# Attention: splitting the queries head by head instead of once a batch

## What was changed

The queries' high parts are made head by head, four units ahead, and their low parts three units ahead, one 128x128 piece in each unit; ahead of the loop four and three pieces are made. TensorE waits for the piece of its unit, in every unit, where it waited once a batch. GpSimd copies the row indices of the next batch's values in the second unit of a batch instead of the fifth; the wait for the value buffer stays in the fifth.

```diff
+        Q_AHEAD, QL_AHEAD = 4, 3
...
+                    if h == 1 and not early(n, HK) and exists(n, HK):
+                        cache.take_rows(pool, i * 2 + (1 + s), 1 - s)
                     if h == V_FROM and not early(n, HK) and exists(n, HK):
-
-                        if u < HK:
-                            pool.wait_ge(mixed, i * TURN)
-                            cache.take_rows(pool, i * 2 + 1, 1)
-                        else:
-                            pool.wait_ge(mixed, i * TURN + HK)
-                            cache.take_rows(pool, i * 2 + 2, 0)
+                        pool.wait_ge(mixed, i * TURN + s * HK)
...
-                def high_queries(b, s, i):
-
-                    act.wait_ge(qk_in[s], (i + 1) * 32)
-                    if not early(b, 2):
-                        act.wait_ge(scored, (b - 1) * HK)
-                    nc.scalar.activation(qh[s], qk[s][:], ACT.Copy).then_inc(q_high, 1)
+                def high_queries(n, s, h, i):
+
+                    if h == 0:
+                        act.wait_ge(qk_in[s], (i + 1) * 32)
+                    if not early(n, TURN):
+                        act.wait_ge(scored, n - (TURN - 1))
+                    queries = slice(h * G, (h + 1) * G)
+                    nc.scalar.activation(qh[s][:, queries], qk[s][:, queries], ACT.Copy).then_inc(q_high, 1)
...
-                    if h == 2 and exists(n, HK):
-                        high_queries(i * 2 + (s + 1), 1 - s, i + s)
-
-                high_queries(0, 0, 0)
+                    if exists(n, Q_AHEAD):
+                        m, w, j = ahead(n, u, i, Q_AHEAD)
+                        high_queries(m, w // HK, w % HK, j)
+
+                for n in range(Q_AHEAD):
+                    high_queries(n, 0, n, 0)
...
-                def low_queries(b, s):
-
-                    dve.wait_ge(q_high, b + 1)
-                    nc.vector.tensor_tensor(ql[s], qk[s][:], f32(qh[s]), ALU.subtract).then_inc(q_low, 1)
+                def low_queries(n, s, h):
+
+                    dve.wait_ge(q_high, n + 1)
+                    queries = slice(h * G, (h + 1) * G)
+                    nc.vector.tensor_tensor(ql[s][:, queries], qk[s][:, queries], f32(qh[s][:, queries]), ALU.subtract).then_inc(q_low, 1)
...
-                    if next_batch and h == 3:
-                        low_queries(i * 2 + (s + 1), 1 - s)
+                    if exists(n, QL_AHEAD):
+                        m, w, j = ahead(n, u, i, QL_AHEAD)
+                        low_queries(m, w // HK, w % HK)
...
-                low_queries(0, 0)
+                for n in range(QL_AHEAD):
+                    low_queries(n, 0, n)
...
                     pe.wait_ge(low, n + 1)
-                    if h == 0:
-                        pe.wait_ge(q_low, i * 2 + s + 1)
+                    pe.wait_ge(q_low, n + 1)
```

## The program it belongs to

```python
B, S, HID = (4, 128, 512)          # of the original; here x is 32 x 32 x 512
D, HQ, HK = (128, 32, 8)
PAGES, PSIZE, NPP = (64, 32, 16)
...
kc = k_cache[block_table].reshape(bsz, L, HK, D)
vc = v_cache[block_table].reshape(bsz, L, HK, D)
k_all = jnp.concatenate([kc, k], axis=1)
v_all = jnp.concatenate([vc, v], axis=1)
...
rep = HQ // HK
k_all = jnp.repeat(k_all, rep, axis=2)
v_all = jnp.repeat(v_all, rep, axis=2)
scores = jnp.einsum('bqhd,bkhd->bhqk', q, k_all) * SCALE
scores = jnp.where(valid[:, None, None, :], scores, -1e+30)
probs = jax.nn.softmax(scores, axis=-1)
o = jnp.einsum('bhqk,bkhd->bqhd', probs, v_all)
```

## Where the time went without the edit

| | |
|---|---|
| time, median of 3 runs | 1836.33 us (1835.83 to 1836.49) |
| the profiled execution's own time; its span | 1835.8 us; 1834.1 us |
| busy in the whole span: TensorE, VectorE, ScalarE, GpSimd | 88%, 62%, 46%, 40% |
| 1000 to 1050 us (attention), busy: TensorE, VectorE, ScalarE, GpSimd | 48.65, 37.55, 41.97, 27.84 us |
| the same stretch: granted TensorE clock, DMA share, rate | 1.00, 0.87, 286 GB/s |
| high part of a unit's keys (L1243, ScalarE, 128x544), x256 | mean 0.654 us |
| low part of a unit's keys (L1302, VectorE, 128x544), x256 | mean 0.723 us, median 0.721, longest 1.029 |
| normalising a unit (L1209, GpSimd, 128x544), x256 | mean 0.841 us |
| TensorE idle ahead of L1385 in 900 to 1100 us, released by L1233 | 5.8 us, 20 times |

### Its profile

One profiled execution on the slowest core, in us unless ns is written; L12 is line 12 of the kernel. 1 busy time (PEld: TensorE's weight loads), 2 busy tenths in 40 slices (PEclk: granted clock), 3 DMA queues, 4 the chain that ended last, 5 costly groups with the idle time before them and its releaser, 6 DMA issues. The chain is left out here.

```text
span 1834.1 us, 33825 instructions
## 1 busy us (share of the span) xinstructions
PE 1620.9 (88%) x9858; PEld 1409.6 (77%) x9858; DVE 1138.3 (62%) x2729; ACT 851.9 (46%) x1804; POOL 732.5 (40%) x682
## 2 busy tenths in 40 slices
PE   0789895999999799999999999999699974769988
PEld 0768774888888599999999999999588852647767
DVE  7344443999995377777777777776345542644663
ACT  1021102455454388888888888887111122522110
POOL 1022113665564256556655665564232215640000
PEclk9999997999999899999999999999899987979999
DMA  3611064333443568887888788875444456920212
GB/s 109 208 46 46 25 212 164 110 120 115 126 127 133 178 208 267 281 275 253 272 280 276 249 268 279 278 254 179 144 138 143 138 197 223 355 92 1 69 51 92
DMA packets 222208, 320.02 MB, mean 174 GB/s; under 512 B 20707, under 2 KB 164739, under 8 KB 219844
## 3 DMA queue, kind: packets, MB, share of 16 engines
q1 hardware_dynamic: 201236, 244.02, 40.5%
q0 software_dynamic: 20912, 75.25, 12.3%
HBM read 265.11 MB, written 54.08 MB: 174 GB/s over the span
## 5 line engine op out<-in xcount | busy, mean ns | idle before, releaser
L1209 POOL TENSOR_SCALAR a_pn<-a_pr,a_rc 128x544 f32<-128x544 f32 x256 | 215.3, 841 | 254.3 <-DVE a_rc L1328 253.2
L1385 PE MATMUL a_oo<-a_ptm,a_vb 128*128 128x128 f32 x2048 | 275.5, 277 | 19.8 <-ACT a_ob L1233 19.8
L1385 PEld LDWEIGHTS a_oo<-a_ptm,a_vb 128*128 128x128 f32 x2048 | 251.8, 191 | 34.8 <-issue 33.3
L1258 ACT ACTIVATE a_pr<-a_sm,a_mx 128x544 f32<-128x544 f32 x256 | 191.8, 749 | 104.1 <-DVE a_mx L1319 102.5
L1319 DVE CUSTOM_DVE_ANT_0 a_sm<-a_sc,a_mask 128x544 f32<-128x544 f32 x256 | 184.8, 722 | 86.0 <-PE a_sc L116 85.7
L1302 DVE TENSOR_TENSOR a_kl<-a_kb,a_kh 128x544 fp32r<-128x544 f32 x256 | 185.0, 723 | 1.4 <-ACT a_kh L1243 0.2
L114 PE MATMUL a_sc<-a_kh,xh 128*128 128x256 f32 (+1 forms) x512 | 169.5, 331 | 10.7 <-DVE a_kl L1302 10.7
L114 PE MATMUL q_acc<-q_wh,xh 128*128 128x512 f32 x384 | 159.5, 415 | 9.7 <-POOL q_wl L895 9.3
L1243 ACT ACTIVATE a_kh<-a_kb 128x544 fp32r<-128x544 f32 x256 | 167.2, 654 | 0.0
L1091 POOL DMA_INDIRECT a_vb<-in_v_rows,a_vidx x128 | 147.6, 1153 | 25.6 <-issue 23.8
L1371 PE MATMUL a_tpm<-ident_sb,a_pn 128*128 128x128 f32 x1024 | 154.0, 273 | 1.1 <-DVE a_ptn L1285 1.0
(11 more groups left out here) (293 smaller groups left out, 3732.4 us busy)
## 6 DMA issues: line engine op xcount, KB each, us to landing
a_kb<-in_kT_pages SPq DMA_DIRECT2D x512, 128.0 KB, 4.6
qk_scr<-q_st SPq DMA_DIRECT2D x80, 256.0 KB, 2.3
gu_raw<-in_w_gu SPq DMA_DIRECT2D x33, 512.0 KB, 3.8
a_qk<-qk_scr SPq DMA_DIRECT2D x32, 512.0 KB, 6.9
o_scr<-a_ob SPq DMA_DIRECT2D x32, 512.0 KB, 4.2
wo_o<-o_scr SPq DMA_DIRECT2D x8, 2048.0 KB, 8.6
e_raw<-in_w_e SPq DMA_DIRECT2D x30, 512.0 KB, 5.9
q_raw<-in_w_qkv SPq DMA_DIRECT2D x12, 1024.0 KB, 5.4
```

The lines of the kernel that those rows point to most:

```text
L1209: nc.gpsimd.tensor_scalar(pn[v][:], pr[v][:], rc[:, v:v + 1], 1.0, ALU.mult, ALU.mult).then_inc(normed, 1)
L1258: nc.scalar.activation(pr[v][:], sm[v][:], ACT.Exp, bias=mx[:, v:v + 1], scale=-1.0, accum_out=den[:, v:v + 1]).then_inc(exped, 1)
L1385: nc.tensor.matmul(oo[:, v, :], vb[s][:, j, h * D:(h + 1) * D], ptm[u % 4][:, j, :], start=j == 0, stop=False)
```

## Forecast, written ahead of the run

TensorE was taken to set the pace, at 2.42 us in every unit. From about 1836 us before, 31 x 1.03 = 31.9 us go, without the start's half a microsecond: 1804.5 us, range 1800 to 1817.

## On the chip

Change in run time: -1.7%.

The changed kernel takes 1805.27 us (median of 4 runs, 1803.88 to 1805.93) against 1836.41 us before (1835.83 to 1838.83): a ratio of 0.9827, 95% interval 0.981 to 0.9844, or 31.1 us less. The profiled execution's span fell from 1834.1 to 1804.1 us.

A forecast was written before the change was run, and what follows sets the result against it.

The forecast's parts named there:

- The price: TensorE's attention stretch: two units a batch are 0.41 and 0.62 us too long; 31 x 1.03 = 31.9 us go.
- the half a microsecond that it allowed for the start: Ahead of the loop: four small splits instead of a whole one may give half a microsecond.
- The eighths: ScalarE and VectorE, each unit: 128-element pieces, 0.31 us each, fill about 0.2 to 0.25 of 0.38 and 0.42 us free.
- The way to the other side: VectorE's key subtraction 0.31 us longer in each unit as GpSimd normalises: 256 units give back 31 us, 1836 us.
- The row-index copy: GpSimd's copy of row indices, moved by the change: off the path before and after.
- The smaller risk: Key pages are wanted about 1 us sooner in each batch, and some could come late; no cost given.

## Looking back

### Why the prediction was right, and where a step of it missed

**The main cause.** The gain of 31.1 us (1836.41 to 1805.27) is the end of two delays in each batch. A whole-batch split held ScalarE for 1.056 us and VectorE, a unit later, for 1.202 us, when these engines had some 0.4 us free in a unit; the exponential came late, the move out of PSUM behind it too, and TensorE's next value product stood waiting. In the kernel before, ScalarE's split, with the exponential and the move out behind it, and VectorE's split, with mask-and-scale and the exponential that waits for it:

```profile
697.67 1.06 ACT L1250 ACTIVATE xh<-a_qk 128x1024 fp32r<-128x1024 f32 x1
698.63 0.74 ACT L1258 ACTIVATE a_pr<-a_sm,a_mx 128x544 f32<-128x544 f32 x1
...
699.36 0.26 ACT L1233 ACTIVATE a_ob<-a_oo 128x128 f32<-128x128 f32 x1
```
```profile
699.78 1.20 DVE L1307 TENSOR_TENSOR xh<-a_qk,xh 128x1024 fp32r<-128x1024 f32 x1
700.91 0.70 DVE L1319 CUSTOM_DVE_ANT_0 a_sm<-a_sc,a_mask 128x544 f32<-128x544 f32 x1
```
```profile
701.65 0.75 ACT L1258 ACTIVATE a_pr<-a_sm,a_mx 128x544 f32<-128x544 f32 x1 [1.00 <-DVE a_mx L1319]
```

TensorE's value products at the same time, the first undisturbed, the other two held up (brackets: idle before, what ended it):

```profile
696.88 0.30 PE L116 MATMUL a_sc<-a_kh,xh 128*128 128x288 f32 x1
697.01 1.05 PE L1385 MATMUL a_oo<-a_ptm,a_vb 128*128 128x128 f32 x8
...
699.76 1.13 PE L1385 MATMUL a_oo<-a_ptm,a_vb 128*128 128x128 f32 x8 [0.18 <-ACT a_ob L1233]
...
702.80 1.13 PE L1385 MATMUL a_oo<-a_ptm,a_vb 128*128 128x128 f32 x8 [0.40 <-ACT a_ob L1233]
```

GpSimd's normalisation was slower there too, 1.69 us instead of 0.72, but the transposes that need it had no idle time ahead of them in 900 to 1100 us, so it was not on the path. With ScalarE's split whole again and the rest changed, the kernel took 1816.93 us; with a burst put on VectorE in the changed kernel, which held it for 1.12 us at the place of the whole split, 1821.71 us. Each brought back one long unit a batch, 2.83 and 2.92 us against 2.42.

**The price was read from the pace, and held.** The prediction took 0.41 + 0.62 us from the distance between units, 31 times, 31.9 us; the half a microsecond that it allowed for the start is not in its 1804.5 us (1836.33 less 31.9 is 1804.4). In the trace the 30 batches in which both long units are seen gave back 30 x 1.04 = 31.3 us. The idle time that the page lists ahead of the value products, 19.8 us, would have been too small a price: each wait shows 0.18 or 0.40 us of idle time, but without a wait a value product begins some 0.17 us before the matmul ahead of it ends (at 697.01 us in the rows above, with the matmul ahead lasting to 697.18), and behind a wait the eight matmuls take 1.13 us instead of 1.05.

**The eighths fit, though the work grew.** Estimated at 0.31 us each from two sizes of the same operation, they took 0.304 us (ScalarE) and 0.270 us (VectorE). Idle time ahead of the exponential fell from 0.38 to 0.18 us and ahead of mask-and-scale from 0.42 to 0.21 us: the 0.2 to 0.25 us forecast for each. Eight small operations take 2.43 and 2.16 us for 1.056 and 1.202, and both engines became busier by 20 us in the whole span, and still TensorE got back to its pace of 2.42 us. The Trainium skill, "Perfetto Trace Analysis", section "Optimizing Scalar/DVE Operations", says that breaking up instructions may let work end sooner where these engines aren't saturated but cause bubbles on others; the trace agrees, with the 20 us of added work and 31 us of gain. The Trainium skill, "VectorE: DVE Perf Modes", section "The TRN2 errata", advises tiles of 512 elements or more, because a latency is paid with each instruction; the added work agrees with the reason, and here pieces of 128 elements gained 31.1 us all the same. Pieces of 512 were not run.

**The way to the other side did not come.** It was that GpSimd's normalisation, beginning at the same time as VectorE's eighth, would stretch VectorE's key subtraction by 0.31 us in each unit, for 1836 us. In the changed kernel that subtraction has the same median as before, 0.721 us, and 0.826 us as its longest, where 1.029 us was the longest before; GpSimd's normalisation took longer instead, 0.77 us in the mean for the 0.72 of an undisturbed unit before, and at the steady pace (900 to 945 us) GpSimd still waits 0.34 us or more for VectorE ahead of each normalisation.

**The row-index copy** was called off the path. Moved alone it left the kernel at 1835.94 us against 1835.87; put back into the changed kernel it left 1807.33 us, which the intervals do not set apart from the changed kernel.

**What missed.** The smaller risk named key pages that come late. No operation that reads them was held up by their transfer; it was the values, once. In one unit near the end (229 of 0 to 255) GpSimd stood for 2.63 us ahead of a gather, that gather and the ones behind it went out late, and TensorE waited, as this timeline of the changed kernel shows for GpSimd and then TensorE:

```profile
1191.20 1.56 POOL L1091 DMA_INDIRECT a_vb<-in_v_rows,a_vidx  x1 [2.63 <-issue]
```
```profile
1204.20 1.16 PE L1388 MATMUL a_oo<-a_ptm,a_vb 128*128 128x128 f32 x8 [1.83 <-DMA a_vb<-in_v_rows,a_vidx]
```

That unit of TensorE took 4.51 us, 2.1 us too long. The kernel before had the same stop in the same unit, 2.43 us, and the slack that its longer batches left hid it: there TensorE's weight load waited 0.4 us for the values of that batch, and the unit took 2.83 us like the others at its place. What GpSimd stood for is open; the profile names nothing that it waited for.

A second loss was put at nothing. Once in each pass of the loop (16 units) one interval is 2.71 us, where before it was mostly 2.59: 13 times 0.12 us, 1.6 us. It is the same chain. In the first unit of a pass mask-and-scale begins about 1.47 us after that unit's first score matmul, in the unit ahead of it 1.23 us (before: 1.36 and 1.22); the move out then begins 0.66 us into the next unit instead of 0.32, and the value product behind it is late. Why VectorE starts late in that unit is open. Two more units, once each, took 2.75 and 2.72 us instead of 2.42, another 0.6 us whose cause is open.

So the attention stretch, with 31.3 us from 30 batches and 1.4 us from the first, less these 4.3 us, became 28.6 us shorter as measured, where the prediction had 31.9. An earlier first score brought 0.6 us (from the first split to the first score 3.00 us before, 2.27 after) and what follows the stretch 0.8 us: 30.0 us between the two profiled executions. The medians lie 31.1 us apart, as the profiled execution was the fastest of its four for the kernel before. The mechanism held, but the closeness of 1804.5 us forecast to 1805.27 measured is in part luck: losses and gains that the prediction did not have partly cancel.

### What to carry to other kernels

When one engine sets the pace, look at the distance between the starts of its repeated work, unit by unit: the odd long units show where to look for the cause, and their excess, not the listed idle time, is the price. A rare long operation on a helper engine is dear when it is longer than that engine's free time in one unit; cut it until a piece fits that free time, even if the pieces cost twice as much in all. Each engine with such a burst is a delay of its own, so cut all of them, and expect the next smallest slack (here, one late gather) to appear once the pace has tightened.

### What the runs showed of the hardware

GpSimd's operations took longer beside VectorE's two-input subtractions. In the kernel before, these rows of GpSimd's and VectorE's timelines lie side by side:

```profile
904.53 1.69 POOL L1209 TENSOR_SCALAR a_pn<-a_pr,a_rc 128x544 f32<-128x544 f32 x1 [2.15 <-DVE a_rc L1328]
906.17 0.79 POOL L1085 COPY a_vidx<-vrow 128x4 int32 x1
907.57 0.72 POOL L1209 TENSOR_SCALAR a_pn<-a_pr,a_rc 128x544 f32<-128x544 f32 x1 [0.62 <-DVE a_rc L1328]
```
```profile
904.42 1.20 DVE L1307 TENSOR_TENSOR xh<-a_qk,xh 128x1024 fp32r<-128x1024 f32 x1
905.55 0.70 DVE L1319 CUSTOM_DVE_ANT_0 a_sm<-a_sc,a_mask 128x544 f32<-128x544 f32 x1
...
906.20 0.71 DVE L1302 TENSOR_TENSOR a_kl<-a_kb,a_kh 128x544 fp32r<-128x544 f32 x1
```

The normalisation that began 0.11 us into the whole split took 1.69 us and ended 0.60 us after the split's end; another takes 0.72 us. The index copy of four elements took 0.79 us as long as a key subtraction ran beside it; elsewhere in these runs it took 0.18 us, in its old place too. The Trainium skill, "SBUF — State Buffer", section "SBUF: two separate sides", says that a VectorE operation with two SBUF inputs and a GpSimd operation that reads SBUF exclude each other for the whole instruction, and that the one that starts first holds on; the 1.69 us row agrees. The copy's row does not show who came first: it starts 0.03 us ahead of the subtraction beside it. So a 0.79 us row on GpSimd may be 0.18 us of work and a wait, and moving it is not worth what the row says.
